# A gather ring of 16 tiles, and the turn-in transposes moved between the two layers of a step

### What is the reference?

```python
x = x + conv_branch(layernorm_over_channels(x))      # dilated dynamic convolutions, group norms
t = to_tokens(x)                                     # 4096 tokens of 128 channels
n = layernorm(t)
vals, idx = top_k(n @ gate_w.T, 2)                   # 8 experts, each token goes to 2 of them
comb = scatter_add(zeros, idx, softmax(vals))
out = zeros_like(n)
for e in range(8):
    h = gelu(n @ w1[e].T + b1[e])                    # 128 -> 512
    y = h @ w2[e].T + b2[e]                          # 512 -> 128
    out = out + comb[:, e:e + 1] * y
x = from_tokens(t + out)
```

### Which lines change?

The ring has 16 tiles: 8 where they were, 8 in `Z`, whose earlier use is over by then. The turn-in due in a step is of pair j+1 instead of j+2, and it stands between `hidden(j)` and `output(j-1)` instead of at the end of the step. On ScalarE its copy stands right behind `gelu(j)` instead of behind `finish` and `turned_out`.

```diff
+        NG = 16
         GX = RX[:, 0:NR * C].rearrange("p (r n) -> p r n", r=NR)
+        GZ = Z[:, 0:(NG - NR) * C].rearrange("p (r n) -> p r n", r=NG - NR)
...
-        g_in = [sem(f"g_in{j}") for j in range(8)]
+        g_in = [sem(f"g_in{j}") for j in range(16)]
...
         def turned_by(j):
             if j < 0:
                 return 1
-            return min(NPAIR, j + 3) if j > KA - 3 else min(KA, j + 3)
+            return min(NPAIR, j + 2) if j > KA - 2 else min(KA, j + 2)
+
+        def gathered(q):
+            r = q % NG
+            return GX[:, r, :] if r < NR else GZ[:, r - NR, :]
...
             def gather(q):
-                if q >= NR and q % 2 == 0:
-                    pool.wait_ge(xt_done, (q - NR) // 2 + 1)
+                if q >= NG and q % 2 == 0:
+                    pool.wait_ge(xt_done, (q - NG) // 2 + 1)
                     pool.sem_inc(pool_held, 1)
-                nc.gpsimd.indirect_dma_start(GX[:, q % NR, :], None, ...).then_inc(g_in[q % NR], 16)
+                nc.gpsimd.indirect_dma_start(gathered(q), None, ...).then_inc(g_in[q % NG], 16)
...
             for j in range(NJ):
                 gelu(j)
+                for k in range(turned_by(j - 1), turned_by(j)):
+                    if k == NPAIR // 2:
+                        for b in range(B // 2, B):
+                            act.wait_ge(rows_out[b], 16)
+                    turned(k)
                 if 1 <= j <= KA:
                     finish(j - 1)
                 for k in range(min(FIRST_OUT, turned_out_by(j - 1)), min(FIRST_OUT, turned_out_by(j))):
                     turned_out(k)
                 for m in ONES_AT.get(j, ()):
                     rows_of_ones(2 + m + 1, OHQ_B, m)
-                for k in range(turned_by(j - 1), turned_by(j)):
-                    if k == NPAIR // 2:
-                        for b in range(B // 2, B):
-                            act.wait_ge(rows_out[b], 16)
-                    turned(k)
...
                 for i in range(2):
                     q = 2 * k + i
-                    pe.wait_ge(g_in[q % NR], 16 * (q // NR + 1))
-                    last = nc.tensor.transpose(IN[:, i * P:(i + 1) * P], GX[:, q % NR, :], prm_("ident"))
+                    pe.wait_ge(g_in[q % NG], 16 * (q // NG + 1))
+                    last = nc.tensor.transpose(IN[:, i * P:(i + 1) * P], gathered(q), prm_("ident"))
...
                 if j < NJ:
                     hidden(j)
+                    for k in range(turned_by(j - 1), turned_by(j)):
+                        turn_in(k)
                 out = range(turned_out_by(j - 1), turned_out_by(j))
                 for k in out[:-1]:
                     turn_out(k)
                 if j >= OLAG:
                     output(j - OLAG)
                 for k in out[-1:]:
                     turn_out(k)
                 for m in ONE_HOTS_AT.get(j, ()):
                     one_hot(2 + m + 1, OHQ_B, m, m, bank(7, 2 * QB), m == 0, m == 3)
-                if j < NJ:
-                    for k in range(turned_by(j - 1), turned_by(j)):
-                        turn_in(k)
```

More of the change, by code:

```diff
@@ L490, in gather @@
             def gather(q):
-                if q >= NR and q % 2 == 0:
-                    pool.wait_ge(xt_done, (q - NR) // 2 + 1)
+                if q >= NG and q % 2 == 0:
+                    pool.wait_ge(xt_done, (q - NG) // 2 + 1)
                     pool.sem_inc(pool_held, 1)
-                nc.gpsimd.indirect_dma_start(GX[:, q % NR, :], None, xra if q < QA else xr, bass.IndirectOffsetOnAxis(
-                    ap=dsti[:, 0, q:q + 1].bitcast(U32), axis=0)).then_inc(g_in[q % NR], 16)
+                nc.gpsimd.indirect_dma_start(gathered(q), None, xra if q < QA else xr, bass.IndirectOffsetOnAxis(
+                    ap=dsti[:, 0, q:q + 1].bitcast(U32), axis=0)).then_inc(g_in[q % NG], 16)
             def scatter(q):
```

### What does the profiler show before the change?

The page is one execution under the profiler, slowest core; times in us unless marked ns, Lnnn a source line. Parts: engine busy times, 40 slices in busy tenths (PEclk is TensorE's granted clock), DMA queues, the critical chain, the costliest instruction groups (busy, mean ns, idle before and its releaser), DMA issues.

```text
span 350.5 us, 4649 instructions
## 1 busy us (share of the span) xinstructions
PE 290.8 (83%) x1454; PEld 203.0 (58%) x1454; DVE 181.4 (52%) x440; ACT 145.7 (42%) x344; POOL 203.4 (58%) x195
## 2 busy tenths in 40 slices
PE   3989899997998971745999999999999999994054
PEld 1235435252343451623898888888888888883032
DVE  3570599989993659987966001221211222222086
ACT  2641312121101075738756565445545544434082
POOL 9300087878790024046767777777777777764271
PEclk9999989697899996596999999999999999998555
DMA  7100000000000000566343565666656656630595
GB/s 302 53 1 2 0 2 0 0 2 0 0 0 0 4 0 21 220 201 212 122 149 113 172 187 181 206 182 187 216 175 177 227 172 178 211 130 23 187 363 192
DMA packets 13768, 41.79 MB, mean 119 GB/s; under 512 B 3121, under 2 KB 3121, under 8 KB 13745
## 3 DMA queue, kind: packets, MB, share of 16 engines
q1 hardware_dynamic: 8640, 29.52, 25.8%
q0 software_dynamic: 4096, 8.40, 7.8%
q10 hardware_dynamic: 1008, 3.59, 2.6%
HBM read 32.05 MB, written 9.44 MB: 118 GB/s over the span
## 4 chain that ended last, share of the span: by engine, by line
PE 65%; DVE 15%; DMA 7%; ACT 5%; issue 4%; POOL 2%; DVEq 0%; SPq 0%; POOLq 0%; ACTq 0%
PE PS L1350 20%; PE PS L1361 19%; PE PS L1224 5%; DVE PRF L818 5%; PE PS L1176 3%; PE PS L1210 3%; DMA X<-x 3%; DVE PRF L1129 2%; PE PS L1271 2%; PE PS L1339 2%; DMA RX<-first_token_rows,dsti 2%; PE PS L1317 2%; PE PS L1372 2%; PE PS L1290 2%; ACT SCR L621 2%
## 5 line engine op out<-in xcount | busy, mean ns | idle before, releaser
L653 ACT ACTIVATE MV<-PS,WE 128x256 f32<-128x256 f32 x156 | 61.1, 474 | 57.3 <-PE PS L1350 57.3
L501 POOL DMA_INDIRECT expert_rows<-RX,dsti x64 | 62.5, 976 | 25.1 <-issue 16.9
L1350 PE MATMUL PS<-SCR,WE 128*128 (+1 forms) x312 | 75.3, 384 | 0.1
L453 POOL TENSOR_TENSOR PRF<-PRF 128x1024 f32<-128x1024 f32 x21 | 49.4, 2359 | 43.0 <-DVE PRF L818 41.3
L1361 PE MATMUL PS<-MV,WE 128*128 128x256 f32 x312 | 73.7, 379 | 0.0
L1361 PEld LDWEIGHTS PS<-MV,WE 128*128 128x128 f32 x312 | 58.9, 190 | 7.9
L1350 PEld LDWEIGHTS PS<-SCR,WE 128*128 128x128 f32 x312 | 57.2, 193 | 7.2 <-issue 0.6
L1089 DVE TENSOR_SCALAR PRF<-PS,WE 128x256 f32 x30 | 14.5, 484 | 79.8 <-PE PS L1361 79.8
L494 POOL DMA_INDIRECT RX<-token_rows,dsti x46 | 44.0, 957 | 14.0 <-issue 14.0
L818 DVE TENSOR_TENSOR PRF<-RX,PS 128x512 f32<-128x512 f32 x66 | 41.7, 676 | 5.1 <-PE PS L1210 5.0
L494 POOL DMA_INDIRECT RX<-first_token_rows,dsti x18 | 20.0, 1111 | 20.7 <-DVE dsti L968 12.0
(11 more groups left out here) (231 smaller groups left out, 371.8 us busy)
## 6 DMA issues: line engine op xcount, KB each, us to landing
WE<-experts SPq DMA_DIRECT2D x39, 514.5 KB
token_rows<-SCR SPq DMA_DIRECT2D x4, 512.0 KB, 3.3
SCR<-expert_rows SPq DMA_DIRECT2D x4, 512.0 KB, 7.9
SCR<-expert_rows ACTq DMA_DIRECT2D x4, 512.0 KB, 8.3
out<-PRF SPq DMA_DIRECT2D x8, 256.0 KB, 2.1
X<-x ACTq DMA_DIRECT2D x2, 512.0 KB, 6.3
X<-x SPq DMA_DIRECT2D x2, 512.0 KB, 8.2
first_token_rows<-SCR SPq DMA_DIRECT2D x2, 512.0 KB, 2.6
```

The lines of the kernel that those rows point to most:

```text
L453: nc.gpsimd.tensor_tensor(SUM2[:, d % 2, :], SUM2[:, d % 2, :], product_buffer(n), ALU.add).then_inc(ring_used, 1)
L501: nc.gpsimd.indirect_dma_start(yr, bass.IndirectOffsetOnAxis(ap=dsti[:, 1, q:q + 1].bitcast(U32), axis=0), YS[:, q % NR, :], None).then_in ...
L653: last = nc.scalar.activation(GF[:, j % 2, c * STEP:(c + 1) * STEP], first_layer(j, c), ACT.Gelu, bias=part(j, "b1")[:, c:c + 1])
L1350: last = nc.tensor.matmul(first_layer(j, c), part(j, "w1")[:, c * P:(c + 1) * P], columns, start=True, stop=True)
```

### What were the times without the change?

| what | value |
|---|---|
| time, median of 3 runs | 353.37 us (353.19 to 354.1) |
| the profiled execution: its time / its span | 352.36 us / 350.5 us |
| TensorE (PE) busy | 290.8 us, 83% of the span |
| GpSimd (POOL) busy | 203.4 us, 58% |
| ScalarE (ACT) busy | 145.7 us, 42% |
| PE busy from 160 to 170 us, granted clock | 7.40 of 10.00 us, 0.77 |
| PE busy from 170 to 300 us, granted clock | 130.0 of 130.0 us, 1.00 |
| POOL's idle time before a gather, ended by a turn-in (L1339) | 1.38, 0.95 and 2.15 us, at 166 to 177 us |
| POOL's idle time between two indirect DMAs from 190 to 300 us | 0.30 or 0.31 us each |

### Did it help?

Run time went up by 5.2%.

The changed kernel takes 372.16 us (median of 10 runs, 370.04 to 374.91) against 353.73 us for the kernel before in the same comparison: a ratio of 1.0518, 95% interval 1.0475 to 1.0561. It is about 18.4 us slower. The profiled execution took 374.64 us, with a span of 372.8 us. The prediction was 356.4 us, range 354.0 to 359.3.

A forecast was written before the change was run, and what follows sets the result against it. TensorE was taken to bound the kernel, busy all the time from 170 to 300 us. Ring 0, loop waits 2.2 us and weight load with no slack 0.8 us gave 353.4 + 3.0 = 356.4 us, range 354.0 to 359.3.

The forecast's parts named there:

- The ring counts 0: GpSimd's gathers: the deeper ring removes waits of 1.38 + 0.95 + 2.15 us at 166 to 177 us, worth 0.
- A new loop through ScalarE: Expert steps: hidden(j+1) needs the copy behind gelu(j), which needs hidden(j); before, the copy was a whole step ahead.
- The loop takes 3.89 us, and stops TensorE only in about ten steps: Steps 1 and odd ones 11 to 27: loop 3.89 us against 3.67 us of work, 0.22 us each, 2.2 us.
- the last, 0.05 us from the copy's end to TensorE's start: End of the loop: TensorE starts 0.05 us after the copy, added to 1.99, 1.57 and 0.28 us.
- The estimate of 0.8 us for a weight load that is no longer hidden and for no slack: First matmul behind a wait has its weight load exposed, and long steps have no slack: 0.8 us together.
- The other side of the forecast: Copy early enough, gathers up to 4 us earlier, expert start 1.5 us shorter: about 352 us; faster 0.07, within 0.3% 0.13.

### Why was the prediction wrong?

The main cause of the measured outcome: the change turns in a pair only one step ahead of the first layer that reads it, so TensorE's queue stops at the wait for the copy in each of the steps 9 to 30, and the register load and address arithmetic that stand behind that wait, hidden before, are paid each time. From step 9 to step 31 the kernel took 100.50 us instead of 83.68 us. With the distance of before put back, and all else of the change kept, it took 353.62 us against 354.27 us.

**The ring counts 0: right.** The prediction said that the deeper ring ends GpSimd's waits for a free tile (4.5 us in all) and that this is worth nothing, since TensorE waits for no gather after the first pair. The waits are gone: in the changed kernel the first 18 gathers follow each other with 0.30 or 0.31 us between them. With the ring of 16 alone the kernel took 354.44 us against 354.27 us.

**A new loop through ScalarE: right.** The prediction said that the next first layer now waits for gelu and the copy behind it. It does, in every step up to step 30 but the two with one-hot matmuls (2 and 3).

**The loop takes 3.89 us, and stops TensorE only in about ten steps: this step failed.** The prediction set a loop of 3.89 us against TensorE's own work of 3.67 or 3.90 us. The loop took 4.05 us where the address is fixed, and 4.52 us or more in each of the steps 9 to 30, so that TensorE stopped in all of them. The term of that sum that was mis-sized most is the last, 0.05 us from the copy's end to TensorE's start. It was measured in front of a turn-in, which has a fixed address and nothing to load or work out behind its wait; nor do the records have an instruction of its own for that wait (L1335 before), as they have for the wait for the copy in each of the 39 first layers (51 ns). The first layer from step 9 on has a register load (0.30 us in the median, as recorded) and an address there, and the measured gap is 0.59 us. Four traces split the step of the changed kernel, 100.50 / 22 = 4.57 us on average from step 9 to step 31:

| part | us per step | where it is read |
|---|---|---|
| TensorE's own work, mean of its short and long steps | 3.80 | 83.68 / 22, before |
| what the loop takes beyond that work, nothing behind the wait | 0.27 | 89.53 / 22 = 4.07, with no register |
| address arithmetic behind the wait, address from a register | 0.12 | (92.27 - 89.53) / 22, load ahead of the wait |
| register load behind the wait | 0.37 | (100.50 - 92.27) / 22, the change |

The prediction had these 22 steps at about +2.0 us for the loop; even without the register work they lost 5.85 us, since after a stop gelu started 2.06 us after the first layer's start (220.54 to 222.60 us, with no register) instead of 1.99 us, and TensorE started 0.15 us after the copy's end instead of 0.05 us. The register work added 11.0 us, two thirds of the 16.8 us. The medians say the same: 372.16 us fell to 365.4 us with the load ahead of the wait and to 361.64 us with no register. The estimate of 0.8 us for a weight load that is no longer hidden and for no slack stood in for all of this. Of the weight load the traces show this: the first one of step 11 started at 211.55 us before the change, 0.11 us ahead of its matmul at 211.66 us; behind the stop of step 12 after the change both started at 223.12 us, and the first layer is recorded with 1.99 us instead of 1.89 us.

**The register line was in view.** The kernel's code shows in `hidden` the wait, then the load of the column, then the matmuls. Before, it cost nothing: in step 9 the load began at 200.9 us and the arithmetic at 201.4 us, and the first layer that used it started at 203.87 us. The prediction asked only whether the data came in time, not what the queue does once it has to stop.

The records show what the wait did to the queue in these steps. The wait for the copy is recorded in TensorE's queue at 222.6 us, right behind the copy's end at 222.53 us, and the load follows at 222.7 us. In step 9, with the copy late, the address arithmetic began at 209.0 us for a matmul at 209.06 us, instead of at 201.4 us for one at 203.87 us; and moving the register load in front of the wait gave back 8.2 us over 22 steps.

**The other side of the forecast**, gathers that start earlier and shorten the start of the expert stage by 1.5 us, didn't come: TensorE's first layer of step 0, at 163.49 us, still started behind the first pair's gather, for which the turn-in waited 3.77 and 1.79 us. From step 0 to step 9 the changed kernel took 3.4 us more; 1.4 us of that is the new loop in steps 4 to 8 (20.86 us instead of 19.46 us), so that steps 4 to 30 hold 18.2 us in all. Another 1.4 us is the first layer of step 1, 3.38 us instead of 1.97 us; from 162 to 172 us the granted clock was 0.50, and 0.87 before. That layer isn't the change's: it was as slow in the profiled execution of the ring of 16 alone (3.22 us, granted clock 0.50), and with the later turn-in alone it took its usual 1.97 us, and steps 0 to 9 took 1.6 us more than before. The profiled execution is 4 us further from before (22.3 us) than the medians are (18.4 us); this slow layer and 1.8 us ahead of the expert stage, where the change does nothing, make up 3.2 us of that.

### What carries over to other kernels?

When a change makes an engine wait for something that used to be ready, read in the code what stands between that wait and the engine's next instruction. Here it was a register load and an address. With the pair turned in two steps ahead of its first layer they stood behind the same wait, and the kernel took 353.62 us against 354.27 us; with the pair turned in one step ahead they cost 11.0 us in 22 steps. Here the pair, which goes from TensorE through ScalarE and back, came early enough two steps ahead and too late one step ahead. If the wait can't be avoided, try the register load in front of it: here that alone gave 365.4 us instead of 372.16 us. Take the price of a restart from a row that has the same things behind its wait: here 0.05 us in front of a turn-in stood for what became 0.59 us.

### What did the runs show of the hardware that was not expected?

From the end of ScalarE's copy to the start of TensorE's matmuls: 0.15 us with a fixed address (204.21 to 204.36), 0.24 to 0.27 us with the address worked out behind the wait (220.57 to 220.81, 224.74 to 225.01), 0.59 us with the register load there too (222.53 to 223.12). The load of one number from SBUF to a register of TensorE's queue is recorded with 296 to 494 ns, 300 ns in the median, and the arithmetic with 37 to 42 ns. In the timeline of the kernel after both show only as idle time of TensorE. The load at 222.7 us and the arithmetic at 223.0 us lie in the 0.58 us before the first layer at 223.12 us, which are put down to the copy; those behind the wait at 227.1 us have the 0.37 us before 227.65 us, which are put down to "issue".

In step 9 of the kernel before, where nothing stopped the queue, the load began 3.0 us ahead of the first layer that used it (200.9 to 203.87).

The first layers that started after such a stop are recorded as longer: 1.97 us with a fixed address (204.36 us) and 1.99 us with one from a register (223.12 us), against 1.89 us in the unbroken stream before (199.98 and 203.87 us).

In front of the first layers the records show the wait for the copy as an instruction of TensorE's queue, EVENT_SEMAPHORE with 51 ns, in all 39 steps. The turn-in of step 0 before the change, started 0.05 us after the copy's end (167.07 to 167.12), has no such record for its wait for the copy. That this makes the difference between 0.05 us and the 0.15 us in front of a first layer with a fixed address is the author's estimate; no run tested it.
